# Feature-major queries and keys with DMA swaps of the rotary halves, adapter matrices modulated per batch, and one explicit instruction order

**Trace summary.** One profiled execution on the slowest core, in us unless ns is written; L12 is line 12 of the kernel. 1 busy time (PEld: TensorE's weight loads), 2 busy tenths in 40 slices (PEclk: granted clock), 3 DMA queues, 4 the chain that ended last, 5 costly groups with the idle time before them and its releaser, 6 DMA issues.

```text
span 330.9 us, 5575 instructions; the slowest of 8 cores (324.5 to 330.9 us)
## 1 busy us (share of the span) xinstructions
PE 267.5 (81%) x1711; PEld 214.7 (65%) x1711; DVE 199.5 (60%) x428; ACT 125.7 (38%) x268; POOL 57.5 (17%) x70
## 2 busy tenths in 40 slices
PE   1659879897999989699999445875976897899994
PEld 1324546565789869597798345645955696587894
DVE  0118698895872537855751789769657987511431
ACT  1000442535734757604663130037132342323643
POOL 4013341324111220203121000020001011101023
PEclk9999998999999999999999695976985599955899
DMA  6999910000000012000000000000000000000000
GB/s 161 319 320 303 317 34 2 8 2 4 3 0 2 0 28 36 0 2 0 2 2 0 2 0 0 0 1 2 0 0 3 0 1 3 0 0 16 2 1 16
DMA packets 7672, 13.15 MB, mean 40 GB/s; under 512 B 4071, under 2 KB 6413, under 8 KB 6877
## 3 DMA queue, kind: packets, MB, share of 16 engines
q1 hardware_dynamic: 7645, 12.82, 13.2%
HBM read 12.31 MB, written 0.51 MB: 39 GB/s over the span
## 4 chain that ended last, share of the span: by engine, by line
PE 55%; DVE 22%; issue 11%; ACT 7%; POOL 2%; DVEq 1%; DMA 1%; POOLq 0%; ACTq 0%; SPq 0%
PE ps L1109 8%; PE ps L913 7%; PE ps L929 7%; PE ps L914 7%; PE ps L230 5%; PE ps L1038 3%; PE ps L1047 2%; PE ps L947 2%; PE ps L1123 2%; DVE shared L458 2%; DVE shared L452 2%; ACT shared L1299 2%; DVE shared L511 1%; ACT L1299 1%; POOL shared L429 1%
## 5 line engine op out<-in xcount | busy, mean ns | idle before, releaser
L1651 DVE TENSOR_TENSOR p_hid<-p_sil,ps 128x256 f32<-128x256 f32 x68 | 27.5, 416 | 36.1 <-ACT p_sil L1299 33.8
L1299 ACT ACTIVATE p_sil<-ps 128x256 f32<-128x256 f32 x68 | 25.6, 383 | 47.5 <-PE ps L914 44.0
L1109 PE MATMUL ps<-shared,w_w 128*128 128x128 f32 x128 | 29.2, 397 | 4.7 <-ACT w_w L1299 4.6
L1109 PEld LDWEIGHTS ps<-shared,w_w 128*128 128x128 f32 x128 | 26.2, 227 | 7.7 <-issue 6.6
L230 PE MATMUL ps<-shared 128*128 128x512 f32 x48 | 26.8, 693 | 1.0 <-ACT shared L358 0.8
L929 PEld LDWEIGHTS ps<-w_w,p_hid 128*128 128x128 f32 x144 | 20.8, 191 | 7.3 <-issue 6.0
L929 PE MATMUL ps<-w_w,p_hid 128*128 128x128 f32 x144 | 22.2, 279 | 3.3 <-DVE p_hid L1651 3.1
L1299 ACT ACTIVATE shared<-ps 128x256 f32<-128x256 f32 (+4 forms) x28 | 12.6, 479 | 29.6 <-PE ps L1038 8.6
L1047 PE MATMUL ps<-w_ident,shared 128*128 128x128 f32 x128 | 16.1, 291 | 9.5 <-DVE shared L1834 9.5
L913 PE MATMUL ps<-p_xnT,w_w_up 128*128 128x256 f32 x64 | 22.9, 445 | 0.8 <-ACT p_xnT L1299 0.8
L929 PEld LDWEIGHTS ps<-w_w_dn,p_hid 128*128 128x128 f32 x128 | 20.2, 209 | 4.8 <-issue 3.2
(11 more groups left out here) (234 smaller groups left out, 488.8 us busy)
## 6 DMA issues: line engine op xcount, KB each, us to landing
w_w<-w SPq DMA_DIRECT2D x1, 2304.0 KB
w_w_up<-w_up SPq DMA_DIRECT2D x1, 2048.0 KB
shared<-w_qkv SPq DMA_DIRECT2D x1, 1536.0 KB, 9.3
late<-early_rows SPq DMA_DIRECT2D x1, 1183.0 KB, 12.1
w_w<-w SPq DMA_DIRECT2D x1, 1152.0 KB
w_w_dn<-w_dn SPq DMA_DIRECT2D x1, 1024.0 KB
shared<-w_out SPq DMA_DIRECT2D x1, 512.0 KB, 11.1
shared<-start SPq DMA_DIRECT2D x1, 353.0 KB, 3.3
```

The costliest lines, as they stand in the source:

```text
L1109: last = nc.tensor.matmul(state[:, h, :], blocks[:, n, first + h].rearrange("p b n -> p (b n)"), U_[:, n, :, first + h], start=True, stop= ...
L1299: return nc.scalar.activation(out_, in_, func, **kw)
L1651: tt(hid[:, u % RING, :], sil[:, u % RING, :], UP_BANK[u % RING][:, CH:2 * CH], ALU.mult).then_inc(mul, 1)
```

**Old kernel.**

| What | Value |
|---|---|
| time, median of 3 runs | 331.29 us (330.73 to 332.82) |
| the profiled execution | 332.87 us, span of its slowest core 330.9 us |
| spans of the 8 cores | 324.5 to 330.9 us |
| mean granted clock of TensorE, slowest core | 0.907 of full speed |
| PE / DVE / ACT / POOL busy, of the span | 81% / 60% / 38% / 17% |
| PE / DVE busy, 0 to 10 us | 2.41 / 0.42 us |
| PE / DVE busy, 10 to 20 us | 5.11 / 2.34 us |
| PE / DVE busy, 40 to 50 us | 7.63 / 9.20 us |
| PE / DVE busy, 60 to 70 us | 9.27 / 8.74 us |
| PE / DVE busy, 100 to 110 us | 9.89 / 4.27 us |
| PE / DVE busy, 150 to 180 us | 29.22 / 16.18 us |
| PE / DVE busy, 180 to 210 us (clock 0.77) | 16.40 / 24.25 us |
| bytes moved, 20 to 30 us | 318 GB/s, DMA share 1.00; nearly idle after 43 us |

**Task.**

```python
# layer 0: a conditional adapter feeds rotary attention (16 heads of 64, 32 steps per sequence)
def _L0_cond_ref(hidden_states, conditions, ...):
    w_down = down_project[None] * (cond @ down_gamma)[:, None] + (cond @ down_beta)[:, None]
    act = relu(einsum('bsd,bdh->bsh', hidden_states, w_down))
    w_up = up_project[None] * (cond @ up_gamma)[:, None] + (cond @ up_beta)[:, None]
    return einsum('bsh,bhd->bsd', act, w_up) + hidden_states
def _L0_attn_ref(x, ...):
    qkv = (layernorm(x) * ln_gamma + ln_beta) @ w_qkv
    q, k, v = heads(qkv)
    rotate = lambda t: concat([t1 * cos - t2 * sin, t2 * cos + t1 * sin], -1)   # t1, t2: halves of a head
    probs = softmax(rotate(q) @ rotate(k).T / 8)
    return (probs @ v) @ w_out + b_out
x = x + _L0_attn_ref(_L0_cond_ref(x, cond, ...), ...)
x = x + _L0_ffn_ref(_L0_cond2_ref(x, cond, ...), ...)    # modulated linear, 8 experts top 2 and a shared one
x = x + _L1_attn_ref(_L1_cond_ref(x, cond, ...), ...)    # attention over heads, recurrence with a solve per step
x = x + _L1_ffn_ref(_L1_cond2_ref(x, cond, ...), ...)    # generated linear, 8 experts top 2
```

**Patch.** The adapter now multiplies its two small matrices by the gates of each batch (VectorE, from gates that TensorE broadcasts), so that a tile goes down, through one masked relu on VectorE, and up, with the residual summed in the same PSUM bank. The first load is cut in two, and the weights of queries, keys and values are loaded as three parts. Queries and keys are projected with features on the partitions, eight matmuls of 128 columns each instead of two of 512; the host reorders the columns so that the two halves of the heads lie 64 partitions apart. ScalarE copies each projection to SBUF, two DMAs of 256 KB swap the halves of partitions, VectorE multiplies by cosine and sine, VectorE adds the keys and GpSimd the queries, and no transposes of queries and keys are left. ScalarE places the keys by head with a mask as its scale. The residual is summed by TensorE into the output's bank. The large later weights are loaded between the swaps, in slices. The turns and `beside` are gone: every engine has one list of steps for the whole program, in which up and down units and scales move freely, and other later steps stand in somewhat other places.

```diff
+    raw = arena([P, 2, PAIRS * P])
+    rc = arena([P, 2, PAIRS * P])
+    rs = arena([P, 2, PAIRS * P])
...
+        def load_part(i):
+            part = slice(i * INNER, (i + 1) * INNER)
+            load(w_qkv[:, part], dram["w_qkv"][:, part], loaded_part[i])
+        def swap(i, t):
+            sp.wait_ge(*(b_act.done("k", t) if i else q_act.done("q", t)))
+            wait_if(sp, *((r_dve[1], "ka") if i else (b_pool, "q")), t - 1)
             for j in range(2):
+                to, of = j * HD, (1 - j) * HD
+                sp.dma_start(rs[to:to + HD, i, :], raw[of:of + HD, i, :]).then_inc(swapped[i], 16)
+        load_part(0)
+        load(tables, dram["tables"], loaded_tables)
+        load_part(1)
+        load_part(2)
+        swap(0, 0)
+        swap(1, 0)
+        load(w_out, dram["w_out"], loaded_out)
+        for t in range(1, TILES):
+            load_rest(sp, LOAD_TURNS[t - 1][0])
+            swap(1, t)
+            load_rest(sp, LOAD_TURNS[t - 1][1])
+            swap(0, t)
+        load_rest(sp, LOAD_TURNS[-1])
...
+        def gates(k):
+            if k == 0:
+                pe.wait_ge(loaded_rows, LOADS)
+            for b in range(k * AB, (k + 1) * AB):
+                last = nc.tensor.matmul(down_gates[:, b, :, :].rearrange("p g a -> p (g a)"), condT[:, b:b + 1].broadcast_to([C, P]),
+                                        w_dgb, start=True, stop=True)
+            last.then_inc(s_pe("down"), 1)
+            pe.wait_ge(*s_act.done("rows"))
+            for t in range(2 * k, 2 * k + 2):
+                last = nc.tensor.matmul(up_gates[:, t, :, :].rearrange("p g d -> p (g d)"),
+                                        cond_rows[:, t * P:(t + 1) * P], w_ugb,
+                                        start=True, stop=True)
+            last.then_inc(s_pe("up"), 1)
+        def lowered(ta):
+            pe.wait_ge(*s_dve.done("down", ta))
+            wait_if(pe, a_act, "xnT", ta - 1)
+            for i in range(2):
+                last = nc.tensor.matmul(psA[:, AT + i * P:AT + (i + 1) * P],
+                                        down_of[:, (2 * ta + i) * GB:(2 * ta + i + 1) * GB, :].rearrange("p b a -> p (b a)"),
+                                        tile_x(2 * ta + i), start=True, stop=True)
+            last.then_inc(a_pe("down"), 1)
+        def raised(ta):
+            if ta == 0:
+                pe.wait_ge(loaded, LOADS)
+            wait_if(pe, a_dve, "xn", ta - 1)
+            for i in range(2):
+                nc.tensor.matmul(psS[:, i * P:(i + 1) * P], tile_x(2 * ta + i), ident, start=(i == 0), stop=False,
+                                 skip_group_check=True)
+            pe.wait_ge(*s_dve.done("up", ta))
+            pe.wait_ge(*a_dve.done("act", ta))
+            for i in range(2):
+                last = nc.tensor.matmul(psS[:, i * P:(i + 1) * P], act[:, i, :], up_of[:, 2 * ta + i, :], start=False, stop=True,
+                                        skip_group_check=True)
+            last.then_inc(a_pe("up"), 1)
...
+        def turned(bank, tile, part):
+            for p in range(PAIRS):
+                last = nc.tensor.matmul(bank[:, p * P:(p + 1) * P], w_qkv[:, part * INNER + p * P:part * INNER + (p + 1) * P],
+                                        xnT[:, tile, :], start=True, stop=True)
+            return last
...
-                pe.wait_ge(*b_pool.done("q", tb))
-                pe.wait_ge(*b_dve.done("qa", tb))
-                for p in range(PAIRS):
-                    last = nc.tensor.transpose(psX[:, p * P:(p + 1) * P], rot[:, 0, p * P:(p + 1) * P], ident[:])
-                last.then_inc(b_pe("qT"), 1)
...
+            nc.tensor.matmul(psS[:, 0:P], tile_x(tile), ident, start=True, stop=False)
...
+            nc.scalar.activation(raw[:, 0, :], psX, ACT.Copy).then_inc(q_act("q"), 1)
...
+        def keys_by_head(tile):
+            sc_.wait_ge(*r_dve[1].done("ka", tile))
+            wait_if(sc_, c_pe, "scores", tile - 1)
+            for h in range(2):
+                nc.scalar.activation(kbd[:, :, :, h, :].rearrange("p a b n -> p (a b) n"), by_step(rc[:, 1, :]), ACT.Copy,
+                                     scale=of_head[:, h:h + 1]).then_inc(h_act(f"k{h}"), 1)
...
-    POOL_ROPE, DVE_ROPE = slice(0, 3 * INNER // 8), slice(3 * INNER // 8, INNER)
+        def queries(tile):
+            pool.wait_ge(*r_dve[0].done("qs", tile))
+            wait_if(pool, c_pe, "scores", tile - 1)
+            nc.gpsimd.tensor_tensor(qT[:].rearrange("p a b -> p (a b)"), rc[:, 0, :], rs[:, 0, :],
+                                    ALU.add).then_inc(b_pool("q"), 1)
...
-        def rope_cos(t, i, psum):
-            name = "qk"[i]
-            dve.wait_ge(*(b_pe if i else q_pe).done(name, t))
-            wait_if(dve, b_pool, name, t - 1)
-            nc.vector.tensor_tensor(rc[:, i, :].rearrange("p (h f) -> p h f", f=HD), psum.rearrange("p (h f) -> p h f", f=HD),
-                                    cos[:].unsqueeze(1).broadcast_to([P, HEADS, HD]), ALU.mult).then_inc(b_dve(name + "c"), 1)
...
-            out, other = slice(j * HALF, (j + 1) * HALF), slice((1 - j) * HALF, (2 - j) * HALF)
-            nc.vector.tensor_tensor(rs[:, i, :].rearrange("p (h f) -> p h f", f=HD)[:, :, out],
-                                    psum.rearrange("p (h f) -> p h f", f=HD)[:, :, other],
-                                    sin[:, out].unsqueeze(1).broadcast_to([P, HEADS, HALF]),
-                                    ALU.mult).then_inc(b_dve(f"{'qk'[i]}s{j + 1}"), 1)
-        def rope_add(t, i):
-            name = "qk"[i]
-            dve.wait_ge(*b_dve.done(name + "s2", t))
-            wait_if(dve, b_pe, name + "T", t - 1)
-            nc.vector.tensor_tensor(rot[:, i, DVE_ROPE], rc[:, i, DVE_ROPE], rs[:, i, DVE_ROPE], ALU.add).then_inc(b_dve(name + "a"), 1)
...
+        def modulated(k):
+            batches = slice(k * AB, (k + 1) * AB)
+            if k == 0:
+                dve.wait_ge(loaded_x, LOADS)
+            dve.wait_ge(*s_pe.done("down", k))
+            nc.vector.tensor_tensor(down_of[:, batches, :], down_gates[:, batches, 0, :],
+                                    w_down.unsqueeze(1).broadcast_to([P, AB, AH]), ALU.mult).then_inc(s_dve("dm"), 1)
+            dve.wait_ge(*s_dve.done("dm", k))
+            nc.vector.tensor_tensor(down_of[:, batches, :], down_of[:, batches, :], down_gates[:, batches, 1, :],
+                                    ALU.add).then_inc(s_dve("down"), 1)
...
+        def own_hidden(ta):
             dve.wait_ge(*a_pe.done("down", ta))
-            wait_if(dve, a_pe, "fold", ta - 1)
-            nc.vector.tensor_tensor(gated[:].rearrange("p (b n) -> p b n", b=AB),
-                                    psA[0:2 * AH, 0:AT].rearrange("p (b n) -> p b n", b=AB),
-                                    dgb[:, ta * AB:(ta + 1) * AB].unsqueeze(2).broadcast_to([2 * AH, AB, N]),
-                                    ALU.mult).then_inc(a_dve("gated"), 1)
+            if ta == 0:
+                dve.wait_ge(owned, OWNED)
+            wait_if(dve, a_pe, "up", ta - 1)
+            nc.vector.scalar_tensor_tensor(out=act[:], in0=psA[:, AT:2 * AT].rearrange("p (i t) -> p i t", i=2), scalar=0.0,
+                                           in1=own_rows[:].unsqueeze(1).broadcast_to([P, 2, P]), op0=ALU.max,
+                                           op1=ALU.mult).then_inc(a_dve("act"), 1)
...
+        def cosines(i, tile):
+            name = "qk"[i]
+            if (tile, i) == (0, 0):
+                dve.wait_ge(loaded_tables, LOADS)
+            dve.wait_ge(*(b_act if i else q_act).done(name, tile))
+            wait_if(dve, *((h_act, "k1") if i else (b_pool, "q")), tile - 1)
+            nc.vector.tensor_tensor(by_step(rc[:, i, :]), by_step(raw[:, i, :]), cos.unsqueeze(1).broadcast_to([P, PAIRS * GB, N]),
+                                    ALU.mult).then_inc(r_dve[i](name + "c"), 1)
+        def sines(i, tile):
+            dve.wait_ge(swapped[i], SWAPS * (tile + 1))
+            nc.vector.tensor_tensor(by_step(rs[:, i, :]), by_step(rs[:, i, :]), sin.unsqueeze(1).broadcast_to([P, PAIRS * GB, N]),
+                                    ALU.mult).then_inc(r_dve[i]("qk"[i] + "s"), 1)
+        def keys(tile):
+            dve.wait_ge(*r_dve[1].done("ks", tile))
+            nc.vector.tensor_tensor(rc[:, 1, :], rc[:, 1, :], rs[:, 1, :], ALU.add).then_inc(r_dve[1]("ka"), 1)
...
         def then():
-            units.to(11)
+            at_gates(0)
+            at_lowered(0)
+            at_raised(0)
+            at_gates(1)
+            at_normalized(0)
+            at_queries(0)
+            at_keys(0)
+            at_lowered(1)
+            at_raised(1)
+            at_queries(1)
+            at_keys(1)
+            at_scores(0)
+            at_normalized(1)
+            gates()
+            at_keys(2)
+            at_values(0)
+            at_queries(2)
+            sums()
+            at_values(1)
+            at_scores(1)
+            at_keys(3)
```

(190 more changed lines are left out.)

1014 lines of the change are left out of this document (465 added, 549 removed).

**Estimate beforehand.** The adapter's handovers bound the kernel until 21.86 us, then VectorE, about nine tenths busy, through attention, then TensorE until about 180 us. Sum: 331.3 - 14 + 1 = 318 us, between 307 and 331.

**Outcome.** New time over old: 0.993, so faster.

The changed kernel takes 329.66 us in the median of 23 runs (327.7 to 337.62) against 331.29 us (330.3 to 335.8) before: a ratio of 0.993, with a 95% interval of 0.991 to 0.996. The forecast was 318 us. Some executions have one die at a lower clock and are left out of all ratios; without them the median of the changed kernel is 328.70 us (18 runs).

What follows compares the result with a forecast made beforehand.

Steps and rivals of the forecast that it cites:

- an attention that ends 14 us earlier: Attention: its end was put 14 us earlier, from an earlier start and changed work per tile.
- a rest that keeps all but 1 us of it: After the attention: 1 to 2 us go back for expert units not yet done; the sum takes 1 us.
- 3 to 4 us per swap: Attention's swaps: the start's load took 3.27 us; swaps stand in the chain, but another tile's work can cover them.
- time won early stays won: After the attention: TensorE is full until about 180 us and starts expert units only as attention ends, keeping early gains.
- The named way to the other side: Swaps queue behind weight slices over 1 MB, VectorE stands still: about 338 us; slower by over 1% had chance 0.10.
- The gates: Start of the adapter chain: the gates were put at 1.0 us.
- the first queries at 12 to 13 us: Start: input lands at about 5 us, then the new adapter chain; first queries some 9 us earlier than before.
- An earlier start of the queries: Start to attention: queries some 9 us earlier, with the attention's end put 14 us earlier.
- The step per tile: Attention tiles: a step of about 12 us, within which GpSimd's query add lies between softmax and the next scores.
- VectorE's rotary work: Attention, per tile: from 6.8 us to five operations of 1024 elements at 1.2 to 1.3 us, about 6.2 us.
- GpSimd's add: Attention: the query add grows from 384 to 1024 columns, 4.4 us; another tile's work can cover it.
- The later reordering: Later part of the program: the reordering was taken as nothing.

**Why the prediction was wrong.**

The forecast was 318 us, from an attention that ends 14 us earlier and a rest that keeps all but 1 us of it. The kernel takes 329.66 us (0.993 of the time before). The main cause is that the swap transfers share one DMA queue with megabyte slices of later weights. With the same slices issued after the last swap, and 17 small loads one tile earlier, the kernel took 321.98 us, 0.976 of the time before; with the swaps left out altogether, 320.92 us. What is left of the gain comes from the last part of the program, where none was forecast.

- **Where the gain went: a swap was priced alone, and ran in a queue.** The forecast took 3 to 4 us per swap and let another tile's work cover it. In the changed kernel a swap takes 5.1 us from issue to landing in the median and 12.0 at most on the slowest core, and VectorE, whose list is fixed, stands still for 5.2 to 9.6 us in all, depending on the core. With the slices issued after the last swap, swaps take 3.7 us in the median and VectorE waits 0.6 us at most. The score maximum of the last tile, VectorE's first step of its softmax, then comes 5.8 us earlier on the median core and the kernel ends 6.7 us earlier (328.70 to 321.98), so the step of the forecast that time won early stays won held there. The Trainium skill's page "DMA: Bandwidth & Descriptors", section "Queues, rings and completion order", says that each DMA engine takes the descriptors of a queue in their order. The trace fits it: the 12.01 us swap was issued 1.1 us behind a slice of 1 MB. It does not show that order alone made the wait: two more slices were issued right behind, and 2.93 MB moved before the swap landed, where the last tile's swaps and the slice ahead hold 2.1 MB. How much of the wait was the place in the queue, and how much the sharing of DMA engines with the slices behind, no run separates.
- **The named way to the other side was the true mechanism, with the wrong weight.** The forecast described just this queueing, gave slower a chance of 0.10 and priced it at 338 us. It happened, but in place of the 20 us between its 338 and the forecast's 318 it cost 6 to 7 us, which left the time near that of before instead of above it. Whether a second queue for the slices would do as well as a later place was not tried.
- **The start was mis-sized.** The gates were put at 1.0 us and the first queries at 12 to 13 us. TensorE needs 3.64 + 1.81 and 3.60 + 1.81 us for the two halves of the gates, 10.9 us together on core 0, and the queries start at 16.5 to 19.1 us, against 21.86 before. On core 1, where they start at 16.5, the second half takes 2.00 + 1.08 us. With the second half of the gates left out, queries start at 16.5 to 16.9 us and the kernel took 327.27 us, 0.990 of the time before: 1 to 2 us from this term, not clear of noise. With the slices moved as well, the last tile's score maximum comes at 80.3 us on the median core instead of 84.1, but the slowest core ends no earlier (320.0 against 320.3 us), so what the gates cost the kernel is open.
- **An earlier start of the queries was taken as an earlier attention.** It was not: the first tile's score maximum comes at 41.1 us on core 0 against 40.6 us before. The trace shows what lies between. VectorE waits 7.3 us for the second pair of tiles to be lowered, which TensorE's list puts behind the first queries and keys, and VectorE's list has that pair's statistics and normalisation among the first tile's rotary products. TensorE idles for 8.1 us until the first keys are placed by head, and then works at half its clock (granted 0.50 from 35 to 45 us; the third tile's keys take 3.78 us there). With matmuls put into the idle time the same keys took 2.05 us, but these matmuls overran it and the start came later still. Another order here was not tried, so how much of the start this holds back is open.
- **The step per tile was put at about 12 us.** From the first to the last maximum three steps took 15.2 us each before, 16.7 us after, and 14.1 us without any swap, on the slowest cores. The operations were sized well: VectorE's rotary work is 2 x 1338 + 2 x 1215 + 1223 ns = 6.3 us per tile (forecast 6.2). GpSimd's add takes 2.35 us, not 4.4: the rate of a 384-column add did not scale to one of 1024 columns. The waits between the operations were not in the forecast.
- **The later reordering, taken as nothing, carries the whole measured gain.** From the second chunk's output projection in layer 1 to its router the cores took 8.7 to 13.3 us before and 7.6 to 7.7 us after. TensorE keeps its full clock there in the new order (granted 1.00 from 290 to 305 us on core 0, against 0.50 to 0.57 before). With the last part put back in its old order the clock fell again on six of the eight cores and the kernel took 333.03 us, 1.011 of the time before. Between the attention and that point the kernel also won about 3 us (last maximum to output projection 203.5 to 205.0 us before, 199.8 to 202.1 after), which no run isolates.

The forecast's 14 us thus splits as far as the runs go: 6 to 7 us lost to the slices beside the swaps, 1 to 2 us at the gates while these stand there, and a start and steps whose other waits no run isolates. Against that stand 4 to 6 us won in the last part, where nothing was expected. That the time came out a little below that of before is the balance of these, with the 3 us won in between; the forecast foresaw none of it.

**What to carry to other kernels.**

A transfer that stands in a dependency chain should not sit among bulk loads in one queue: price it with what is queued around it at that moment, and issue bulk loads after the last urgent one if their readers allow it, as moving six slices won 6.7 of 328.7 us here. An operation that starts earlier helps only if the next step's other inputs come earlier too, so follow each one to its last release. And when a change reorders the whole program, look at the granted clock of the late stages: the order of the last part was worth 4 to 6 us here.

**What the runs showed of the hardware.**

In the changed kernel TensorE is idle from 30.8 to 39.0 us; its granted clock falls to 0.50 (1.2 GHz) there, and it is still there from 40 to 45 us, when work has come back. Windows of core 0, columns as above:

```profile
30.00:35.00 5.00, 0.84 (x8) 0.65 (x6) 3.84 (x4) 0.89 (x1) 2.88 (x2) 0.96 0.79 199
35.00:40.00 5.00, 1.04 (x41) 1.07 (x45) 3.65 (x4) 3.24 (x4) 0.00 (x0) 0.50 0.88 306
40.00:45.00 5.00, 4.09 (x48) 3.51 (x40) 4.37 (x9) 1.20 (x2) 0.00 (x0) 0.50 0.72 213
45.00:50.00 5.00, 5.00 (x22) 3.77 (x21) 2.00 (x7) 3.45 (x4) 1.05 (x1) 0.68 1.03 261
```

The Trainium skill's page "TensorE: Matmul & The Clock Gate", section "What's actually happening", describes two levels set by recent activity; the 0.50 here and the 1.00 in other stretches agree.

At the start the clock's row can't be read that way. On core 1 the granted clock reads 1.00 from 0 to 15 us, yet the same matmuls of the gates (x16 in the trace) take 3.65 us the first time and 2.00 us the second; on core 0 the second time takes 3.67 us. TensorE's timeline of the changed kernel, core 1:

```profile
3.48 3.65 PE L234 MATMUL ps<-shared 64*128 64x64 f32 x16 [3.48 <-DMA shared<-start_rows]
...
11.88 2.00 PE L234 MATMUL ps<-shared 64*128 64x64 f32 x16
```

With the other half of those gates (L239: 1.08 us on core 1, 2.02 on core 0) this puts about 2.5 us between the first queries of the two cores (16.5 and 19.1 us), and the slowest core is the metric. By these durations the first matmuls of this kernel are to be priced at nearly twice their later time.
